# Setup joined to the block of sort, projection and MLP, and edges placed in three pieces instead of two

## What was changed

Setup is no block of its own any more: its programs are handed to the second block, where each engine runs them. SyncE, ScalarE and GpSimd run their loads and masks first; what DVE does of it runs behind the first placing pass. SyncE's loads for the tiles' windows follow those for the src windows. The temporary tiles of setup lie in free rows of `xh`. Waits on `made` and on the new `set_up` stand where the end of the block was relied on. The placing runs over three pieces of the edge columns (0 to 98, 98 to 392, 392 to 784), with 100 steps for each.

```diff
 
 
-def build_setup(nc, w, dram, n_rows, groups):
+def setup_programs(nc, ctx, w, dram, n_rows, groups):
...
+    s = Space(nc, ctx, "su_")
+    assert 3 * HD * D // P == 6 * D and W * P <= 2 * D and tiles <= 2 * D
+
+    def rows(lo, hi):
+        return w["xh"][:, lo:hi, :].rearrange("p t d -> p (t d)")
+
+    wqkv = rows(22, 28).rearrange("p (c n) -> p c n", n=3 * HD)
+    wout = rows(28, 29).rearrange("p (c n) -> p c n", n=MUL)
+    mlp4 = rows(29, 30)
+    send = rows(30, 32).bitcast(I32)[0:windows, 0:W * P]
+    spans = rows(32, 34).bitcast(I32)[0:1, 0:tiles]
+    iota_i = rows(34, 35).bitcast(I32)[:, 0:P]
...
+    def load_weights(sync):
+        sync.dma_start(send, dram["dst_row"].rearrange("g a e -> (g a e)").rearrange("(p e) -> p e", p=windows)).then_inc(send_in, 16)
...
+    def place_windows(sync):
+        sync.wait_ge(base_i_ready, 1)
+        sync.dma_start(dram["base"].rearrange("a (p c) -> (a p) c", c=1), base_i[:, :]).then_inc(base_out, 16)
+        for name, tile, ready in (("offset", offset_i, offset_i_ready), ("start", start, start_ready),
+                                  ("span", span_i, span_ready)):
+            sync.wait_ge(ready, 1)
+            sync.dma_start(dram[name].rearrange("a (p c) -> (a p) c", c=W), tile[:, :]).then_inc(base_out, 16)
+        sync.wait_ge(base_out, 64)
+        sync.dma_start(w["base"][:, :], dram["base"]).then_inc(base_in, 16)
+        sync.dma_start(spans, dram["span"]).then_inc(base_in, 16)
+
+    def load_more_weights(act):
+        act.dma_start(w["wup"][:, 0, :], dram["L1_gnn_W_up0"]).then_inc(loaded, 16)
...
+    def make_masks(pool):
+        pool.memset(w["mlp1"][:, :], 0.0).then_inc(cleared, 1)
...
+    def split_weights(dve):
+        dve.memset(w["eps"][:, :], EPS).then_inc(set_up, 1)
+        dve.wait_ge(send_in, 16)
+        by_tile = send.rearrange("p (u e) -> p u e", u=W)
+        dve.tensor_reduce(least[:, :], by_tile, AX.X, ALU.min).then_inc(tiles_ready, 1)
...
+        dve.wait_ge(base_in, 32)
+        dve.tensor_reduce(widest[:, :], spans, AX.X, ALU.max).then_inc(widest_ready, 1)
+        dve.wait_ge(widest_ready, 1)
+        dve.tensor_copy(w["widest"][:, :], widest[:, :]).then_inc(set_up, 1)
+        dve.wait_ge(loaded, 16 * N_LOADED)
+
+        dve.tensor_copy(w["mlp4_hi"][:, :], mlp4).then_inc(split, 1)
+        dve.tensor_copy(w["wqkv_hi"][:, :, :], wqkv[:, :, :]).then_inc(split, 1)
+        dve.wait_ge(split, 2)
+        dve.tensor_tensor(w["wqkv_lo"][:, :, :], wqkv[:, :, :], w["wqkv_hi"][:, :, :].bitcast(F32), ALU.subtract).then_inc(set_up, 1)
+        dve.tensor_tensor(w["mlp4_lo"][:, :], mlp4, w["mlp4_hi"][:, :].bitcast(F32), ALU.subtract).then_inc(set_up, 1)
+
+
+        k = (SILU_2MOM / HID ** 0.5) / (2 * MUL) ** 0.5 / 10.0
+        for c, factor in enumerate((k, k / 3.0 ** 0.5, k, k)):
+            dve.tensor_scalar(w["wout"][:, c, :], wout[:, c, :], factor, None, ALU.mult).then_inc(set_up, 1)
+
+    def masks_made(eng):
+        eng.wait_ge(made, 7)
+
+    def setup_done(eng):
+        eng.wait_ge(set_up, 1 + 3 + 1 + 2 + 4)
+
+    return load_weights, place_windows, load_more_weights, make_masks, split_weights, masks_made, setup_done
...
     buckets = n_rows // BUCKET
     half = columns // 2
+    pieces = ((0, columns // 8), (columns // 8, half), (half, columns))
     assert buckets <= P and half <= D
     with ExitStack() as ctx:
...
+        (load_weights, place_windows, load_more_weights, make_masks, split_weights, masks_made,
+         setup_done) = setup_programs(nc, ctx, w, dram, n_rows, groups)
         block = ctx.enter_context(nc.Block())
...
                 "(p t) -> p t", p=P)).then_inc(src_in, 16)
             sync.dma_start(dst, dram["dst_row"].rearrange("g a e -> (g a e)").rearrange(
                 "(p t) -> p t", p=P)).then_inc(dst_in, 16)
+            load_weights(sync)
             sync.wait_ge(located, 11)
             sync.dma_start(dram["src_base"].rearrange("a (p c) -> (a p) c", c=2), base_i[:, :]).then_inc(base_out, 16)
             sync.dma_start(dram["src_span"].rearrange("a (p c) -> (a p) c", c=2), span_i[:, :]).then_inc(base_out, 16)
             sync.wait_ge(base_out, 32)
             sync.dma_start(w["src_base"][:, :], dram["src_base"].to_broadcast([P, windows])).then_inc(base_in, 16)
             sync.dma_start(spans[:, :], dram["src_span"]).then_inc(base_in, 16)
+            place_windows(sync)
+            masks_made(sync)
 
             def load(i, n):
                 t, j = 4 * i + n, n % 2
@@ -418,6 +432,7 @@
                 dve.tensor_scalar(member[:, n % 4, :], bucket[:, :], float(n), None, ALU.is_equal).then_inc(member_ready, 1)
...
             dve.wait_ge(made, 7)
             dve.tensor_copy(later_b[:, :], later[:, :]).then_inc(split, 1)
+            masks_made(dve)
             dve.tensor_copy(pick[:, :], w["ident"][:, :]).then_inc(split, 1)
             dve.tensor_copy(edge[:, :, :], edge_i[:, :, :]).then_inc(located, 1)
...
             def choose(k):
-                side, n = k // buckets, k % buckets
+                (lo, hi), n = pieces[k // buckets], k % buckets
                 after(dve, reached, k - 3)
                 after(dve, placed, k - 3)
-                dve.tensor_scalar(member[:, k % 4, 0:half], bucket[:, side * half:(side + 1) * half], float(n), None,
+                dve.tensor_scalar(member[:, k % 4, 0:hi - lo], bucket[:, lo:hi], float(n), None,
                                   ALU.is_equal).then_inc(chosen, 1)
 
             def put(k):
-                side = k // buckets
+                lo, hi = pieces[k // buckets]
                 dve.wait_ge(reached, k + 1)
                 after(dve, placed, k)
-                dve.copy_predicated(place[:, side * half:(side + 1) * half], member[:, k % 4, 0:half].bitcast(I16),
-                                    ps_reached[k % 4]).then_inc(placed, 1)
+                dve.copy_predicated(place[:, lo:hi], member[:, k % 4, 0:hi - lo].bitcast(I16),
+                                    ps_reached[k % 4][:, 0:hi - lo]).then_inc(placed, 1)
                 if k % buckets == buckets - 1:
                     dve.wait_ge(placed, k + 1)
-                    dve.tensor_copy(w["spot"][:, side * half:(side + 1) * half],
-                                    place[:, side * half:(side + 1) * half]).then_inc(spot_ready, 1)
-
-            straight_pipeline(2 * buckets, [(0, choose), (3, put)])
+                    dve.tensor_copy(w["spot"][:, lo:hi], place[:, lo:hi]).then_inc(spot_ready, 1)
+                if k == buckets - 1:
+                    split_weights(dve)
+
+            straight_pipeline(len(pieces) * buckets, [(0, choose), (3, put)])
             dve.wait_ge(base_in, 32)
...
         @block.scalar
         def _(act):
+            load_more_weights(act)
             act.wait_ge(src_in, 16)
...
 
+            setup_done(act)
             software_pipeline(act, tiles, 4, [(1, deviation), (4, copy_turned), (2, normalise)])
...
         def _(pool):
+            make_masks(pool)
             pool.memset(later[:, :], 1.0).then_inc(made, 1)
...
             pool.wait_ge(record_ready, 2)
             for t in range(columns):
-                if t % half == 0:
-                    pool.wait_ge(spot_ready, t // half + 1)
+                for n, (first, _) in enumerate(pieces):
+                    if t == first:
+                        pool.wait_ge(spot_ready, n + 1)
                 after(pool, sorted_out[t % 8], 16 * (t // 8))
...
             pe.wait_ge(split, 4)
-            for k in range(2 * buckets):
-                side, n = k // buckets, k % buckets
+            for k in range(len(pieces) * buckets):
+                (lo, hi), n = pieces[k // buckets], k % buckets
                 pe.wait_ge(chosen, k + 1)
                 after(pe, placed, k - 3)
-                pe.matmul(ps_reached[k % 4], later_b[:, :], member[:, k % 4, 0:half], start=True, stop=False)
+                pe.matmul(ps_reached[k % 4][:, 0:hi - lo], later_b[:, :], member[:, k % 4, 0:hi - lo], start=True, stop=False)
                 for digit in (begin_hi, begin_lo):
-                    last_sum = pe.matmul(ps_reached[k % 4], pick[0:buckets, n:n + 1].to_broadcast([buckets, P]),
-                                         digit[0:buckets, side * half:(side + 1) * half], start=False, stop=(digit is begin_lo))
+                    last_sum = pe.matmul(ps_reached[k % 4][:, 0:hi - lo], pick[0:buckets, n:n + 1].to_broadcast([buckets, P]),
+                                         digit[0:buckets, lo:hi], start=False, stop=(digit is begin_lo))
                 last_sum.then_inc(reached, 1)
+            setup_done(pe)
 
             def turn(i, n):
                 t, j = 4 * i + n, n % 2
...
                 with nc.cleanup_on_exit():
-                    build_setup(nc, w, dram, n_rows, groups)
                     build_project(nc, w, dram, n_rows, n_edges)
```

(99 more changed lines are left out.)

## The program it belongs to

```python
h = relu(layernorm(x))
K, Q, V = h @ Wk + bk, h @ Wq + bq, h @ Wv + bv          # 8 heads of 32
att = exp((Q[src] * K[dst]).sum(-1) / sqrt(32))          # by head
att = att / segment_sum(att, src)[src]
agg = segment_sum(att * V[dst], src)
x = x + (h + relu(relu(relu(agg) @ Wa + ba) @ Wf + bf))

h = relu(layernorm(x))
x0, x1 = h[:, :128] @ W_up0, h[:, 128:] by W_up1
t = edge_attr_8                                          # 8 radial features
for W in (W_mlp1, W_mlp2, W_mlp3): t = 1.679 * silu(t @ W / sqrt(rows of W))
w1, w2, w3, w4 = split(t @ W_mlp4)
messages = products of w1..w4, x0[src], x1[src], edge_attr_4
x = x + linear(segment_sum(messages, dst)) / 10
```

## Baseline

| | us |
|---|---|
| Time, median of 3 runs (4214.1 to 4216.63) | 4214.94 |
| The profiled execution, its time | 4234.23 |
| Its span | 4232.6 |
| GpSimd busy | 2729.4 (64%) |
| TensorE busy, matmul | 3596.9 (85%) |
| DVE busy | 3042.1 (72%) |
| ScalarE busy | 1609.8 (38%) |

### Profiler output for the unedited kernel

One profiled execution on the slowest core, in us unless ns is written; L12 is line 12 of the kernel. 1 busy time (PEld: TensorE's weight loads), 2 busy tenths in 40 slices (PEclk: granted clock), 3 DMA queues, 4 the chain that ended last, 5 costly groups with the idle time before them and its releaser, 6 DMA issues. The chain is left out here.

```text
span 4232.6 us, 77814 instructions
## 1 busy us (share of the span) xinstructions
PE 3596.9 (85%) x21792; PEld 3025.3 (71%) x21792; DVE 3042.1 (72%) x7236; ACT 1609.8 (38%) x3250; POOL 2729.4 (64%) x2597
## 2 busy tenths in 40 slices
PE   5777887777517889989989885999999999999977
PEld 3456754444305777777777764999999999999977
DVE  7875622222117888888888864999999999999953
ACT  0012246666401444444444442333333333333347
POOL 0277777777767877877777752666666666666620
PEclk9999989999859999999999997999999999999989
DMA  2049933333217777777777753888888888888868
GB/s 86 1 129 213 256 98 101 100 99 99 79 33 202 204 205 202 207 205 211 202 204 204 205 146 123 216 218 217 216 217 217 218 218 220 218 217 216 218 179 292
DMA packets 373069, 752.61 MB, mean 178 GB/s; under 512 B 107410, under 2 KB 167506, under 8 KB 372548
## 3 DMA queue, kind: packets, MB, share of 16 engines
q0 software_dynamic: 182784, 485.87, 44.3%
q1 hardware_dynamic: 173988, 241.25, 19.4%
q10 hardware_dynamic: 15904, 20.63, 1.4%
HBM read 535.84 MB, written 211.66 MB: 177 GB/s over the span
## 5 line engine op out<-in xcount | busy, mean ns | idle before, releaser
L1585 POOL DMA_INDIRECT ms_node<-s_tab,ms_lane_send x784 | 802.7, 1024 | 623.1 <-DVE ms_prods L1712 473.7
L612 POOL DMA_INDIRECT record<-w_record,w_spot x784 | 820.0, 1046 | 387.7 <-issue 229.4
L876 POOL DMA_INDIRECT at_rows<-kv_tab,at_record x784 | 874.3, 1115 | 271.1 <-issue 233.8
L1828 PEld LDWEIGHTS ms_ps_m<-ms_near_y,ms_prods 128*128 128x128 f32 x6272 | 795.9, 191 | 45.4 <-issue 0.2
L1828 PE MATMUL ms_ps_m<-ms_near_y,ms_prods 128*128 128x96 f32 x6272 | 814.7, 273 | 0.0
L1744 ACT ACTIVATE ms_dot<-ms_node,ms_lane_y 128x128 f32<-128x128 f32 x784 | 313.5, 400 | 946.1 <-DVE ms_dot L1690 913.9
L1707 DVE TENSOR_TENSOR ms_prods<-ms_ps_w,ms_node 128x384 f32<-128x384 f32 x784 | 430.1, 549 | 0.0
L1159 PE MATMUL at_ps_b<-at_m,at_near 128*128 128x264 f32 x1568 | 402.7, 398 | 13.0 <-DVE at_m L968 11.9
L1150 PE MATMUL at_ps_q<-at_q_window,at_near_t 128*128 128x256 f32 x1568 | 385.9, 387 | 19.3 <-DVE at_rows L957 18.1
L1705 DVE TENSOR_TENSOR ms_prods<-ms_ps_w,ms_node 128x256 f32<-128x256 f32 x784 | 329.8, 421 | 68.0 <-PE ms_ps_m L1828 67.0
L1807 PE MATMUL ms_ps_w<-w_mlp_hi,ms_h_parts 128*128 128x512 f32 x784 | 344.5, 439 | 23.4 <-DMA ms_h_parts<-parts 23.2
(11 more groups left out here) (197 smaller groups left out, 6990.2 us busy)
## 6 DMA issues: line engine op xcount, KB each, us to landing
msg_sum<-ms_sums POOLq DMA_DIRECT2D x112, 512.0 KB, 6.5
ms_h_parts<-parts SPq DMA_DIRECT2D x196, 256.0 KB
msg_sum<-w_zeros SPq DMA_DIRECT2D x50, 512.0 KB
ou_tot<-msg_sum SPq DMA_DIRECT2D x50, 512.0 KB, 5.1
parts<-pj_hT_hi SPq DMA_DIRECT2D x98, 256.0 KB, 2.1
parts<-pj_hT_lo SPq DMA_DIRECT2D x98, 256.0 KB, 2.1
att_sum<-at_window_sums POOLq DMA_DIRECT2D x112, 132.0 KB
at_q_window<-q_tab SPq DMA_DIRECT2D x112, 128.0 KB
```

What stands on the lines that cost most here:

```text
L612: pool.indirect_dma_start(dram["record"], bass.IndirectOffsetOnAxis(ap=w["spot"][:, t:t + 1], axis=0), w["record"][:, t, :], None).then_in ...
L876: pool.indirect_dma_start(rows[:, k % 3, u, :], None, dram["kv_tab"], bass.IndirectOffsetOnAxis(ap=record[:, k % 4, u, 1:2], axis=0)).then ...
L1585: pool.indirect_dma_start(node[:, n, :, :].rearrange("p m c -> p (m c)"), None, dram["s_tab"], bass.IndirectOffsetOnAxis(ap=lane_send[:, k ...
L1828: return pe.matmul(ps_m[b][:, bass.ds(offset + first, PAD + SPAN)], prods[:, k % 4, product, :], places, start=False, stop=(k % W == W - 1 ...
```

## Expected

The first stage was taken as bound by GpSimd's scatter of 784 columns, 1.36 us each; starting it 69 us earlier (32 + 37) gains about 70 us: 4215 - 70 = 4145 us, range 4122 to 4172.

## Measured

The edit saved 1.5% of the run time.

The changed kernel takes 4154.99 us (4151.97 to 4155.03, 4 runs), the kernel before 4215.27 us (4214.1 to 4216.63, 4 runs). The ratio is 0.9851, 95% interval 0.9839 to 0.9863: 60 us faster, where 70 were forecast. The profiled execution took 4155.03 us, its span is 4153.4 us.

What follows compares the result with a forecast made beforehand.

Steps and rivals of the forecast that it cites:

- 70 were forecast: Whole kernel: scatter and second chain end together, about 70 us gained, later stages unchanged; 4215 - 70 = 4145 us.
- 32 us from the setup block: Start of counting: without the block before it, near 4.5 us instead of 36.5 us, 32 us less.
- 37 us from a narrow first placing pass: First placing pass: 98 columns instead of 392, 100 steps in 50 us instead of 87, 37 us less.
- The narrow step: Placing step of 98 columns: 500 ns; DVE needs about 330 ns, but TensorE still loads three sets of weights.
- the danger that was named: Narrow steps bound by DVE-TensorE handover, 1.1 us each in two passes: second chain 132 us later, 4245 us; slower 0.03.
- The second piece: Its spot comes 100 us after the first's; the first piece occupies the scatter for 133 us, so no wait.
- The two terms behind the 100 us: Before the second spot: DVE's part of setup, 31 us, and 294 columns at about 700 ns a step.
- the second chain: Placing, projection and MLP: end 32 us later, at 1171 us, together with the scatter at 1172 us.
- its term of 31: Setup's part on DVE, now behind the first placing pass: 31 us more in the second chain.
- 33 were put down: Placing in the second chain: two passes for one, 50 + 70 - 87 = 33 us more.
- The head start: Start of the scatter: near 104 us instead of 173.6 us, 69 us earlier.

## Review

### Why the prediction was right, and which step was not

**The main cause is the earlier start of the scatter.** GpSimd sends the 784 columns of edge records to their sorted places by indirect DMAs, needs 1060 to 1068 us from the first to the last in all seven profiled executions of the six kernels here, and attention waits for the last: its first instruction on the records (`at_place`) began 11.2 to 11.7 us after the last column was issued in all seven, wherever that lay between 1167.8 and 1264.6 us. The change starts the scatter at 106.1 us instead of 173.6 us, 67.5 us sooner, and the kernel is 60 us faster (4154.99 against 4215.27 us). With that start alone put back to 201.4 us, by having GpSimd wait for the second piece, the kernel took 4245.89 us: 95.3 us later at the start, 90.9 us at the end. With 52 extra copies on DVE ahead of the projection, which moved DVE's end of the stage 19.5 us back, it took 4151.1 us. So GpSimd's chain is the one that counts, and the other (placing, projection and MLP on DVE, TensorE and ScalarE) has room.

**What starts it sooner.** The forecast was 32 us from the setup block that no longer stands in front, and 37 us from a narrow first placing pass. Measured: counting begins 31.7 us sooner (4.8 against 36.5 us), the first mark of placing 31.0 us sooner, and the pass takes 54.2 us instead of 90.5, 36.3 us less. Each alone gave about its part: with only the pieces of 98, 294 and 392 columns the scatter started 38.5 us sooner and the kernel took 38.5 us less (4180.34 against 4218.87 us); with only setup merged it started 31.1 us sooner and the kernel took 20.4 us less (4198.47 us). 38.5 + 20.4 = 58.9 us, near the 60 of both. Why merging alone paid 11 us less than its head start stays open: its `at_place` began 31.5 and 26.7 us sooner than in the two profiled executions of the kernel before, and what follows that instruction took 2963 to 2980 us in the seven executions, 2979.5 in this one.

**The narrow step.** A step of the first pass, 98 columns wide, was forecast at 500 ns, more than DVE's own work, because TensorE still loads three sets of weights for each; 100 steps took 54.2 us, so 542 ns each. The reason was right, the size a little small, and the danger that was named, 1.1 us a step from the handover between the engines, did not come: 542 ns at 98 columns and, from 124.7 to 201.6 us, 769 ns at 294. In the changed kernel TensorE was busy without a gap while DVE was not (columns: length, then busy us and count for PE, PEld, DVE, ACT, POOL, then the granted clock, the DMA share and GB/s):

```profile
45.00:50.00 5.00, 1.08 (x4) 0.84 (x4) 4.57 (x12) 0.00 (x0) 0.00 (x0) 0.50 0.00 0
50.00:60.00 10.00, 8.83 (x51) 8.86 (x51) 7.61 (x41) 0.00 (x0) 0.00 (x0) 0.50 0.03 8
60.00:105.00 45.00, 45.00 (x254) 45.00 (x253) 35.32 (x170) 0.00 (x0) 0.00 (x0) 0.50 0.01 1
```

Weights were being loaded in 45.00 of 45 us while DVE worked 35.32. But the price was not that of the kernel before: there the two longer loads of a step took 205 and 196 ns, mostly at a granted clock of 1.00, here 348 and 333 ns at 0.50. Three loads of 142, 348 and 333 ns add up to 823 ns in a step of 542, so they overlap, and the forecast had neither the lower clock nor the overlap. That 500 ns came so near is partly luck.

**The second piece** was in time: its places were to be written 100 us after those of the first piece, while GpSimd was still busy with that one. They were written at 201.6 us, 96.6 us after the first, when GpSimd had issued about 72 of the first 98 columns. The two terms behind the 100 us were both off and cancelled. DVE's part of setup took 19.5 us (105.1 to 124.7) and not 31, mostly since its wait for `spans` was 8.2 us and not 16.7, and the pass of 294 columns took 76.9 us and not 70.

**The step that failed** is the second chain: placing, projection and MLP were to end 32 us later, at 1171 us, level with the scatter. They ended at 1126.1 us, 46 us ahead of it. Placing did end 29.7 us later, near the 32 forecast (last `spot` at 293.9 against 264.2 us), partly by luck: setup on DVE cost 11.5 us less than its term of 31, and the narrow pass and the second one, less the pass that they stand for, 54.2 + 76.9 - 90.5 = 40.6 us where 33 were put down. But the 1138.8 us that it was added to came from an execution whose projection was slow: 277.0 us from the first to the last statistics, against 251.1 us when the same kernel was profiled again, and 241.3 us in the changed kernel. Against that second profile the chain ends 18.2 us later: 30.7 us from placing, less 9.8 us of projection and 2.7 us behind it. The forecast added each delay whole to the chain's end, and the traces do not bear that out either: with the 52 copies, where the projection began 31.9 us later than in the changed kernel, it took 12.1 us less. Whether a later projection is shorter as a rule or was so by chance in these executions was not tested. The miss cost nothing here, as this chain is not last; it made the two seem level, and 30 us more on DVE seem dangerous.

**70 forecast, 60 measured.** The head start was 67.5 us and not 69. The rest is no more than the spread of executions, though no run shows that it is nothing else. The kernel before took 4215.27 us in one set of runs and 4218.87 us in the other; against the latter the gain is 63.9 us, as much as the stage's end moved by the second profile (1248.1 to 1184.2 us). The first profiled execution of the kernel before took 4234.23 us, 19 us over its median, and its attention stage, from the first to the last `at_place`, 1238.8 us against 1231.2 in the second: its span alone would have told of a gain of 79 us.

### What to carry to other kernels

Where one engine has a long queue of equal work, at a rate that the change leaves as it is, and a later stage waits for the last of it, the start of the first counts: cut the first piece that feeds it small, move all work that it does not need behind that piece, and check that the second piece is there before the first is used up (here the second was there after 97 us, with 72 of 98 columns issued). Extra passes on engines that end earlier are then free up to their slack, which the wait at the stage's end shows (57.4 us here), as long as they do not slow the queue itself. Take that slack from more than one profiled execution: the projection took 277.0 and 251.1 us in two executions of one kernel.

### What the runs showed of the hardware

TensorE's clock. It fell to 0.50 (1.2 GHz) at 45 to 50 us, when TensorE was busy for 1.08 of 5 us between counting and placing, and stayed there for the whole narrow pass, although TensorE was busy for all of 60 to 105 us. With the steps 392 columns wide (setup merged alone) it fell at the same place and was back at 1.00 (2.4 GHz) from 60 us on:

```profile
45.00:50.00 5.00, 1.08 (x4) 0.84 (x4) 4.57 (x11) 0.00 (x0) 0.00 (x0) 0.53 0.00 0
50.00:60.00 10.00, 8.23 (x33) 5.38 (x33) 8.04 (x28) 0.00 (x0) 0.00 (x0) 0.72 0.03 8
60.00:140.00 80.00, 62.86 (x273) 33.80 (x272) 69.86 (x182) 0.00 (x0) 0.00 (x0) 1.00 0.00 1
```

With the pieces alone the narrow pass stood later, and the clock went with it, so it goes with the narrow steps and not with the time since the start:

```profile
80.00:90.00 10.00, 9.79 (x56) 9.82 (x57) 7.33 (x39) 0.00 (x0) 0.00 (x0) 0.50 0.41 107
90.00:134.00 44.00, 44.00 (x249) 44.00 (x248) 34.76 (x166) 0.00 (x0) 0.00 (x0) 0.50 0.21 75
```

The Trainium skill, "TensorE: Matmul & The Clock Gate", Part 1, says that the throttled state is the default and that activity releases it. The wide pass agrees: 1.00 from 60 us on. In the narrow pass a PE and PEld busy in all of 45 us had not released it, so a busy line of the profile is not enough to expect the full clock. The bars there overlap (those of the three matmuls of a step are 300, 428 and 411 ns long, and a step takes 542 ns), so the line does not say how much of TensorE was at work. What held it down there was not tested, nor what a narrow pass would take at 2.4 GHz.

The scatter's rate. An indirect DMA of 128 records held GpSimd for 0.97 us and the next followed 0.30 us later where nothing slowed it, as in these rows of the changed kernel from the time after the MLP (start, duration, idle before):

```profile
1169.91 0.96 POOL L632 DMA_INDIRECT record<-w_record,w_spot  x1 [0.30 <-issue]
1171.18 0.97 POOL L632 DMA_INDIRECT record<-w_record,w_spot  x1 [0.30 <-issue]
1172.45 0.97 POOL L632 DMA_INDIRECT record<-w_record,w_spot  x1 [0.30 <-issue]
```

Over the whole scatter it waited 8.8 us for DMAs to land. The Trainium skill, "Perfetto Trace Analysis", on the DMA instruction issued by GpSimd, says that its bar ends when the descriptors are written and not when the data has moved. The trace agrees: bars of 0.97 us, and a median of 2.5 us to landing in the kernel before. So the spacing of 1.27 us is not the time that the data takes.

But the scatter is not always that fast. During the MLP every second bar took 1.25 us, the one that began while DVE's subtraction was running:

```profile
700.27 0.97 POOL L632 DMA_INDIRECT record<-w_record,w_spot  x1 [0.30 <-issue]
...
701.26 0.69 DVE L552 TENSOR_TENSOR pj_hT_hi<-pj_x,pj_hT_hi 64x512 fp32r<-64x512 f32 x1 [2.14 <-ACT pj_x L605]
...
701.54 1.25 POOL L632 DMA_INDIRECT record<-w_record,w_spot  x1 [0.30 <-issue]
...
703.10 0.97 POOL L632 DMA_INDIRECT record<-w_record,w_spot  x1 [0.31 <-issue]
```

From 600 to 1000 us 71 or 72 columns started in every 100 us, 1.4 us each, against 78 from 400 to 500 us, beside the projection, with the DMA engines full. The longest bar, 3.80 us, began at 120.57 us beside the subtraction of 3.36 us in setup's part on DVE, which began at 120.18 us:

```profile
120.18 3.36 DVE L255 TENSOR_TENSOR w_wqkv_lo<-w_xh,w_wqkv_hi 128x3072 fp32r<-128x3072 f32 x1
...
120.57 3.80 POOL L632 DMA_INDIRECT record<-w_record,w_spot  x1 [0.30 <-issue]
```

Bars of 3.8 us stand only in the three kernels in which that subtraction ran beside the scatter (longest 1.44 to 1.49 us in the other four traces). With one longer bar for each of the 196 subtractions, an estimate from these bars is 196 x 0.28 = 55 us, most of what parts the 1066 us from 784 x 1.27 = 996. The whole MLP lay inside the scatter in all seven traces, so the total stayed within 8 us all the same. No run moved those subtractions, so that they hold the bars is read from the order in time and not shown by an experiment.

The projection took 277.0, 251.1, 248.2, 236.8, 241.3, 243.1 and 229.2 us in seven profiled executions: 48 us of spread in one stage whose DMA share was 0.93 to 1.00 in all seven. They stand here in the order kernel before (twice), setup merged alone, pieces alone, changed kernel, scatter held back, DVE held back. It may not all be chance: the three that began at 253 to 265 us took 248 to 277 us, the four that began at 292 to 327 us took 229 to 243. It had no effect on the time, as the stage does not end last.
